# Routing of a 16-expert layer moved into the attention loop, with shared and routed experts in one block of units

## The edit

`route` is gone. A `Router` object does its work in pieces inside the attention loop: logits for each image as soon as its `y_t` is there; choices, counts and places for three batches of four images at fixed steps of the loop; the two comparison tables for eight images on GpSimd, and their products on TensorE. The fourth batch and the tables of the last eight images are done during the first three shared units, which now run ahead of the experts. The other five shared units run behind them. Gathering rows uses `row_of`; an expert's rows are scattered by GpSimd straight to the place of their (token, choice) pair in `y2_dram`, which the token stage fills with zeros, and plain loads on the sync queue bring them back for the weighted sum. The rounded part of the weights moves from VectorE to ScalarE, the remainder from GpSimd to VectorE; the expert loop is written out, not rolled. Shared weights are loaded and split near the end of attention.

```diff
 def attend(...):
+    ROUTE = [dict(shift=(r, 4), prob=(r, 6), first=(r, 7), taken=(r + 1, 0), second=(r + 1, 1), chosen=(r + 1, 2),
+                  sums=(r + 2, 3), place=(r + 2, 5), again=(r + 2, 6), rows=(r + 3, 0), slot=(r + 3, 1),
+                  gates=(r + 3, 2))
+             for k in range(router.INSIDE) for r in [BI * k + 6]]
+    HOTS = {w + 9: w for w in range(router.LISTED)}
+    LISTS = {w + 10: w for w in range(router.LISTED)}
...
+                        w = u - 1                                  # tensor, step i == 1
+                        if real(w):
+                            pe.wait_ge(yt_ready, w + 1)
...
+                            for q in range(QT):
+                                last = product(psum[Z][:, S + q * E:S + (q + 1) * E],
+                                               [(y_t[:, dt, QT * P * w + q * P:QT * P * w + (q + 1) * P], router.rw[:, dt])
+                                                for dt in range(DT)])
+                            last.then_inc(lg_ps, 1)
...
+class Router:
+    BATCH, INSIDE, LISTED, BY_POOL = 4, 3, 8, 12
...
+    def hot_rows(self, eng, G, w, buf, done):
+        ps, cs = self.rows_of[buf]
+        eng.wait_ge(self.slot_ready, w // self.BATCH + 1)
+        for m, t in itertools.product(range(2), range(self.QT)):
+            tile = self.QT * w + t
+            G.tensor_scalar(ps[:, m, t], self.iota_p, self.pmod[:, m, tile:tile + 1], None,
+                            ALU.is_equal).then_inc(done, 1)
+            G.tensor_scalar(cs[:, m, t], self.iota_s, self.column[:, m, tile:tile + 1], self.ids[:, m, tile:tile + 1],
+                            ALU.is_equal, ALU.mult).then_inc(done, 1)
...
+        for n, (m, t) in enumerate(itertools.product(range(2), range(self.QT))):      # list_rows
+            ins = self.nc.tensor.matmul(bank, ps[:, m, t], cs[:, m, t], start=(start and n == 0),
+                                        stop=(stop and n == last))
...
 def experts(...):
+    UNITS = ([("s", n) for n in range(FIRST)] + [("e", n) for n in range(E)]      # FIRST = 3
+             + [("s", n) for n in range(FIRST, T // 4)])
...
+                        if (i, j) == (FIRST - 1, 2):               # vector
+                            dve.wait_ge(router.list_ps, T // router.QT)
+                            router.indices(link, list_bank, pair_of[:], row_of[:], rows_ready)
...
+            def send(n):                                           # gpsimd
+                for s in range(NS):
+                    pool.wait_ge(yb_ready, R[unit_of(n)] * n + s // 2 + 1)
+                    G.indirect_dma_start(y2_dram,
+                                         bass.IndirectOffsetOnAxis(ap=pair_of[:, NS * n + s:NS * n + s + 1], axis=0),
+                                         yb[:, s], None).then_inc(sent[n % 2], 16)
...
+            for t in range(T):                                     # sync, behind the last scatter
+                if t >= YG:
+                    sp.wait_ge(comb, 2 * (t - YG) + 2)
+                sp.dma_start(yg[:, t % YG], y2_v[t]).then_inc(yg_in[t % YG], 16)
```

More of the change, by code:

```diff
@@ L8 @@
+import itertools
 import math
@@ L42, in start, with make_tokens @@
         self.base, self.k = base, 0
[L45 to L75, removed]
+def make_tokens(nc, x, log_dt, inv_A_real, A_imag, B_ri, ident, bank_all, psum, h_dram, weights, router, y2_dram):
     C, S, N, _ = x.shape
@@ L670, in _ @@
             pool.wait_ge(pool_const, 4)
-            fill(va[:, :, :, :, DH:DH + 1], 1.0)
+            fill(va[:, :, :, 0:17 * NH].rearrange("p n t (h r) -> p n t h r", h=NH)[:, :, :, :, DH:DH + 1], 1.0)
             def deviation(which, stat, n):
@@ L734, in _ @@
                     GT(ht, ht, y[:], ALU.add).then_inc(r_done, 1)
+                if c in HOTS:
+                    need(pool, router.list_ps, HOTS[c])
+                    router.hot_rows(pool, nc.gpsimd, HOTS[c], 0, router.rows_hot)
+                for k, at in enumerate(ROUTE):
+                    if at["chosen"][0] == c:
+                        pool.wait_ge(router.picked, k + 1)
+                        need(pool, router.sums_ps, k)
+                        router.count(pool, link, nc.gpsimd, k)
             pool.wait_ge(r_done, C)
@@ L828, in _ @@
                         o_copy(c, 0)
+                    for k, at in enumerate(ROUTE):
+                        if at["shift"] == (c, i):
+                            router.exponentials(act, k)
+                        if at["sums"] == (c, i - 1):
+                            act.wait_ge(router.sums_ps, k + 1)
+                            router.copy_places(sums_bank())
+                    if (c, i) == (C + 1, 3):
+                        act.wait_ge(sw_loaded, 64)
+                        for whole, high, low in shared_w.pieces(0, *shared_w.shared()):
+                            A_(high, whole, ACT.Copy).then_inc(sw_high, 1)
         @block.vector
@@ L960, in _ @@
                         row_stats(c + 5)
+                    if i == 4 and c in LISTS:
+                        w = LISTS[c]
+                        dve.wait_ge(router.list_ps, w + 1)
+                        need(dve, list_added, w)
+                        need(dve, m_copied, min(2 * c + 3, 2 * C))
+                        need(dve, router.pos_ready, sum(at["sums"] <= (c, i) for at in ROUTE))
+                        router.add_rows(list_bank(w), w).then_inc(list_added, 1)
+                    for k, at in enumerate(ROUTE):
+                        if at["shift"] == (c, i):
+                            router.shift(dve, link, k)
+                        if at["prob"] == (c, i):
+                            router.probabilities(dve, link, k)
+                            dve.wait_ge(router.prob_ready, k + 1)
+                        if at["first"] == (c, i):
+                            router.match(link, 0)
+                        if at["taken"] == (c, i):
+                            router.take(link, 0)
+                        if at["second"] == (c, i):
+                            router.strike(link)
+                            router.match(link, 1)
+                        if at["chosen"] == (c, i):
+                            router.take(link, 1)
+                            dve.nop().then_inc(router.picked, 1)
+                        if at["place"] == (c, i):
+                            dve.wait_ge(router.pos_ready, k + 1)
+                            router.places(link, 0)
+                        if at["again"] == (c, i):
+                            router.places(link, 1)
+                        if at["rows"] == (c, i):
+                            router.rows_in_tile(link, k)
+                        if at["slot"] == (c, i):
+                            router.slots(link, k)
+                        if at["gates"] == (c, i):
+                            router.gates(dve, link, k)
+                    if (c, i) == (C + 1, 4):
+                        dve.wait_ge(sw_high, 3)
+                        for whole, high, low_ in shared_w.pieces(0, *shared_w.shared()):
+                            TT(low_, whole, high.bitcast(F32), ALU.subtract)
         @block.tensor
@@ L1146, in _ @@
                             need(pe, yt_ready, u)
+                            need(pe, router.lg_ready, u)
+                            need(pe, router.pos_ready, sum(at["sums"] <= (c, i) for at in ROUTE))
+                            need(pe, list_added, sum(h <= c for h in LISTS))
                             o_transposed(t, 1, Z)
@@ L1197, in pieces, with experts, is_expert, unit_of @@
                 (rdn[0:r, f], dn[0:r, 0, f], dn[0:r, 1, f])]
-def route(nc, router_w, router_b, ident, psum, y_t, slots, slot_of, gate, weights, CAP):
-    D, E = router_w.shape
-    DT = D // P
+def experts(nc, weights, router, ident, psum, h_tok, y_t, y_dram, y2_dram, out):
+    E, D, F, CAP = weights.E, weights.D, weights.F, router.CAP
+    DT, FT = weights.DT, weights.FT
+    FW = [min(P, F - P * f) for f in range(FT)]
     T = y_t.shape[2] // P
-    NCH = T // 4
+    NTOK = T * P
     NS = CAP // P
[L1215 to L1220, removed]
+    FIRST = 3
+    TAIL = router.INSIDE
+    LIST_AT = {(0, 1): (8,), (0, 2): (9,), (1, 0): (10,), (1, 2): (11,), (2, 0): (14,), (2, 1): (15,)}
+    LIST_AFTER = {0: (12, 13)}
+    BUFFER = {8: 0, 9: 1, 10: 0, 11: 1, 12: 2, 13: 0, 14: 1, 15: 2}
+    gate = router.gate
+    XB0, GB, UB, DB = 0, 2, 4, 6
+    V, A_, G = nc.vector, nc.scalar.activation, nc.gpsimd
+    TT, STT = V.tensor_tensor, V.scalar_tensor_tensor
+    mm = nc.tensor.matmul
+    PARTS = ((0, 0), (1, 0), (0, 1))
+    XB = -(-DT * NS // 4)
+    YG = 8
+    UNITS = ([("s", n) for n in range(FIRST)] + [("e", n) for n in range(E)]
+             + [("s", n) for n in range(FIRST, T // 4)])
+    NU = len(UNITS)
+    def is_expert(i):
+        return 0 <= i < NU and UNITS[i][0] == "e"
+    def unit_of(n):
+        return FIRST + n
+    NT = [NS if is_expert(i) else 4 for i in range(NU)]
```

(142 more changed lines are left out.)

1050 lines of the change are left out of this document (504 added, 546 removed).

## What the kernel has to compute

```python
h = tokens(log_dt, inv_A_real, A_imag, B_ri, x)              # (16, 256, 256)
h = h + attention(layernorm(h))                              # 16 heads of 16
y = layernorm(h).reshape(4096, 256)
probs = softmax(y @ router_w + router_b)                     # 16 experts
vals, idx = top_k(probs, 2); vals /= sum(vals) + 1e-9
pos = place of each (token, choice) pair in its expert's list, pairs in order of token
within = pos < 640
expert_inputs[idx, pos] = y[token] * within
expert_outputs = silu(e_in @ w_gate) * (e_in @ w_up) @ w_down   # F = 352
out = y + shared_mlp(y) + sum over the 2 choices of vals * within * expert_outputs[idx, pos]  # + h
```

## The kernel as it stood

| | before |
|---|---|
| median of 3 runs | 985.98 us (982.84 to 989.57) |
| profiled execution's own time | 987.02 us, its span 985.0 us |
| PE, DVE, POOL, ACT busy | 81%, 68%, 49%, 42% |

### Its profile

The page is one execution under the profiler, slowest core; times in us unless marked ns, Lnnn a source line. Parts: engine busy times, 40 slices in busy tenths (PEclk is TensorE's granted clock), DMA queues, the critical chain, the costliest instruction groups (busy, mean ns, idle before and its releaser), DMA issues. The chain is left out here.

```text
span 985.0 us, 19227 instructions
## 1 busy us (share of the span) xinstructions
PE 800.4 (81%) x7017; PEld 678.7 (69%) x7017; DVE 667.8 (68%) x1219; ACT 414.6 (42%) x869; POOL 480.8 (49%) x558
## 2 busy tenths in 40 slices
PE   3255368999999999989452489999999899879997
PEld 2255366677777777755212388999899899868886
DVE  6999346788888888782269456546646646527777
ACT  4211121677777777766110034434434434423331
POOL 1998222344554545232404645545545645247762
PEclk9566775899999999999775589999999999989999
DMA  4022479577576667720300243344344444033443
GB/s 144 12 56 66 114 104 161 77 100 109 80 109 112 87 100 113 96 47 23 110 1 0 47 113 107 123 128 140 118 129 141 116 123 150 28 96 114 132 128 97
DMA packets 95345, 94.88 MB, mean 96 GB/s; under 512 B 25192, under 2 KB 90408, under 8 KB 95272
## 3 DMA queue, kind: packets, MB, share of 16 engines
q1 hardware_dynamic: 87928, 74.62, 35.5%
q0 software_dynamic: 6912, 18.88, 7.2%
q10 hardware_dynamic: 432, 0.39, 0.2%
HBM read 45.01 MB, written 23.07 MB: 69 GB/s over the span
## 5 line engine op out<-in xcount | busy, mean ns | idle before, releaser
L880 DVE TENSOR_REDUCE mx<-bank 128x2 f32<-128x512 f32 x256 | 164.8, 686 | 43.4 <-PE bank L1004 43.1
L1545 PE MATMUL bank<-xt,egu 128*128 128x320 f32 (+1 forms) x1152 | 186.7, 317 | 4.2 <-DVE xt L1665 3.0
L1545 PEld LDWEIGHTS bank<-xt,egu 128*128 128x128 f32 (+1 forms) x1152 | 172.3, 183 | 5.1 <-issue 3.6
L823 ACT ACTIVATE pr<-bank 128x512 f32<-128x512 f32 x256 | 139.4, 598 | 39.3 <-PE bank L1008 39.1
L1630 ACT ACTIVATE sg<-bank 128x320 f32<-128x320 f32 (+3 forms) x120 | 56.1, 468 | 195.7 <-PE bank L1545 195.7
L1698 DVE TENSOR_TENSOR hf<-bank,sg 128x320 f32<-128x320 f32 (+3 forms) x120 | 63.4, 528 | 107.5 <-ACT sg L1630 104.5
L1004 PE MATMUL bank<-ks,qs 48*128 48x256 f32 x512 | 102.6, 320 | 11.1 <-DVE mx L880 8.0
L1686 DVE TENSOR_TENSOR hid<-hf,hid 128x320 fp32r<-128x320 f32 (+3 forms) x120 | 105.8, 882 | 0.5
L1008 PE MATMUL bank<-qs,ks 50*128 50x256 f32 x512 | 98.9, 310 | 2.1 <-ACT pr L823 2.1
L1004 PEld LDWEIGHTS bank<-ks,qs 48*128 48x128 f32 x512 | 73.5, 196 | 36.4 <-issue 15.1
L1752 POOL DMA_INDIRECT xg<-y_scratch,slots x80 | 80.3, 1004 | 27.0 <-issue 21.0
(11 more groups left out here) (206 smaller groups left out, 1443.8 us busy)
## 6 DMA issues: line engine op xcount, KB each, us to landing
ks<-qk SPq DMA_DIRECT2D x96, 128.0 KB, 5.2
qs<-qk SPq DMA_DIRECT2D x93, 128.0 KB, 4.2
expert_rows_scratch<-yb SPq DMA_DIRECT2D x16, 640.0 KB, 3.3
raw<-in_L_ffn_w_gate_dram SPq DMA_DIRECT2D x16, 352.0 KB, 3.3
raw<-in_L_ffn_w_up_dram SPq DMA_DIRECT2D x16, 352.0 KB, 3.8
h_scratch<-h_out SPq DMA_DIRECT2D x32, 128.0 KB, 2.8
y_scratch<-y SPq DMA_DIRECT2D x16, 256.0 KB, 2.8
raw<-in_L_ffn_w_down_dram SPq DMA_DIRECT2D x16, 256.0 KB, 3.9
```

The costliest lines, as they stand in the source:

```text
L823: A_(pr[:, 2 * (i % 4) + k].rearrange("p t s -> p (t s)"), psum[S2B + k], ACT.Exp, scale=SCALE).then_inc(p_ready, 1)
L880: nc.vector.tensor_reduce(mx[:, :, 2 * j + k], psum[S1B + k].rearrange("p (t s) -> p t s", t=QT), AX.X, ALU.max).then_inc(s1_max, 1)
L1545: last = mm(psum[bank + k][0:FW[f], 0:cw], gu_w(b, l, dt, g, f), x_view(b, r)[:, dt, c0:c0 + cw], start=(m == 0), stop=(m == 3 * DT - 1))
```

## Forecast, written ahead of the run

TensorE was taken to bound attention and the experts, with a VectorE and GpSimd routing chain on the path between. The terms 985 - 85 + 20 + 8 + 10 - 5 gave 933 us; predicted 930 us, range 902 to 955 us.

## Timing with the edit

New time over old: 0.9517, so faster.

The changed kernel takes 940.34 us (median of 6 runs, 934.79 to 942.01) against 986.12 us (median of 6); the ratio is 0.9517, with a 95% interval of 0.9488 to 0.9545. The profiled execution, 933.0 us of span, is the fastest of these: its span is 52.0 us under that of the kernel before, while the medians differ by 45.8 us. What follows divides the 52.0 us.

What follows compares the result with a forecast made beforehand.

Steps and rivals of the forecast that it cites:

- stretch between attention and experts, less what is left in it: Between attention and the first expert: three shared units fill the routing time, up to 85 us go; first gather leaves 8 us.
- attention longer: In attention: TensorE is full, so added list and logit products and stalls from the longer VectorE chain cost 20 us.
- experts: In the experts: GpSimd no longer splits weights, VectorE and ScalarE take that over; 5 us gained from better order.
- shared units and weighted sum at the end: At the end: VectorE's 31.0 us weighted sum must fit beside four shared units instead of seven; 10 us lost.
- The price: In attention: 64 list products took 14.4 us, 413 ns each at half clock; added products at most 41 us, about half at full clock.
- The way to a slower kernel: In attention: VectorE becomes the limit, each of 16 images costs about 5 us more, about 1,000 us in all; slower given 0.05.

## Review

### Why the prediction came out, and which steps missed

The forecast was 930 us, between 902 and 955 (its terms add up to 933); 940.34 us were measured. The gain has two main causes of about the same size. First, routing no longer stands between attention and the experts as a stretch of its own: the 84.4 us from the end of attention (the last `y_t`) to the first expert product became 60.1 us with 33.6 us of shared units in it, so 57.9 us left the path; attention took 30.1 us of that back and the end 4.8 us, which leaves 23 us. Second, the 16 experts take 29.0 us less, mostly because TensorE no longer waits for rows that VectorE splits late; with only the splitting of the weights moved to other engines, in the kernel before, 21 us went. The forecast gave the first cause 47 us and the second 5. That the sum came out was luck: the terms were far off and cancelled.

| term | forecast | measured in the spans |
|---|---|---|
| stretch between attention and experts, less what is left in it | -85 + 8 = -77 | -57.9 (60.1 - 33.6 - 84.4) |
| attention longer | +20 | +30.1 |
| experts | -5 | -29.0 |
| shared units and weighted sum at the end | +10 | +4.8 (33.6 - 28.8) |
| sum | -52 | -52.0 |

The spans are those of the two profiled executions; by the medians the gain is 45.8 us, so the two sums agree better than the times do.

*The stretch.* Right in kind, but 8 us were forecast to be left in it, and 26.5 us are (60.1 less 33.6). The step that failed took the last batch's routing to be hidden but for the gather. The changed kernel from the end of attention to the first expert product:

```profile
512.67:517.59 4.92, 1.89 (x9) 1.81 (x9) 1.37 (x2) 1.26 (x2) 2.43 (x3) 0.50 0.28 87
517.59:562.48 44.89, 43.59 (x248) 36.55 (x248) 35.51 (x105) 15.31 (x24) 23.09 (x32) 0.96 0.13 41
562.48:572.78 10.30, 2.66 (x11) 1.89 (x11) 2.07 (x4) 1.58 (x3) 7.86 (x9) 0.64 0.36 110
```

The first shared unit starts 4.9 us after attention. The units then take 44.9 us instead of 33.6, with TensorE busy 43.6: the second half of the products that make the list of tokens, which the forecast put at nothing, runs between the units' own (64 records, eight in 0.85 us), and the first unit runs partly at a granted clock of 0.50 (12 products in 4.55 us at first, 2.8 us later). The first gather and the turning of its rows hold TensorE for the last 10.3 us. With no shared unit ahead of the experts the last batch's routing and the gather took 45 us by themselves, and the kernel 952.45 us, 12.8 us more than the changed one. There attention ended at 511.8 us and the stretch was 47.8 us, so routing inside the loop by itself saved 36.6 us of the stretch and cost 29.2 us of attention, 7.4 us net; running the units ahead gave more than that.

*Attention.* The mechanism was right, the size was not: 20 us were forecast, and the added products took 27.4 us, nearly the whole of the 30.1 us. With 13.4 us of them left out, attention ended 12.7 us earlier. The price was misread twice. It took the mean duration of a list product, 413 ns at a granted clock of 0.50; but these durations overlap, and 64 of them kept TensorE busy 14.4 us, 0.225 us each. And it took the products to stay as they were, while `hot_p` and `tok_col` were fp32r tables and the new ones are f32: the trace has 64 records for 64 products before, and 64 records for 32 products now. One record costs the same (40 took 8.84 us at a clock of 0.50, where no unit ran ahead), so a product costs twice as much. Too high a price per record and too few records cancelled in part. The way to a slower kernel, VectorE becoming the limit of attention, did not come: it is busy 237.77 of 280 us in attention, 4 us more than before.

*The experts.* This step failed most: 5 us were forecast, 29.0 us measured. That GpSimd stops splitting weights was seen, but put down as 5 us of better order. In the kernel before, a VectorE operation that reads two tiles from SBUF took 3.19 us instead of 0.48 us once in every expert, beside GpSimd's 3.23 us of making the weights' remainder; the next expert's rows were split late, and TensorE waited 20.1 us in all. With the rounding moved to ScalarE and the remainder to VectorE, and the order of units, routing and turns kept, the kernel before took 967.18 us, 21 us less, and the operation a mean of 479 ns. The row was in reach: the same operation showed a mean of 885 ns from 600 to 940 us and 685 ns on larger tiles at the end, where GpSimd only issues transfers. The Trainium skill, page "SBUF — State Buffer", section "SBUF: two separate sides", says that VectorE and GpSimd share one pair of ports under an exclusive lock and that an operation of VectorE with two SBUF inputs blocks against a GpSimd operation that reads SBUF; the trace of the kernel before agrees, 3.19 us beside 3.23 us. With GpSimd's remainder of the gate and up weights put back into the changed kernel, early in GpSimd's order, the kernel took 942.75 us, 3 us more with overlapping intervals: the same operation again takes 3.01 us once in an expert, but TensorE waits only 2.3 us for VectorE in all the experts. So the changed kernel also leaves room for the long operation; whether by the order of the turns, the rounding on ScalarE or the loop written out is open. So is what takes one expert from 17.42 us, with only the splits moved, to 17.01 us in the changed kernel.

*The end.* Right, mechanism included: 10 us were forecast because VectorE's weighted sum of the expert rows would no longer fit beside the last units, and it does not. In the changed kernel VectorE is busy 42.9 of 45 us from 876 to 921 us, and TensorE 35.0. With one of the two expert rows of each token left out of the sum, the kernel took 924.92 us, 15 us less, with all transfers kept. The 4.8 us in the table also hold a pause of 4.5 us between the two blocks of before that is gone, so the loss itself is near 9 us.

### What to carry to other kernels

Work moved beside a full TensorE costs nearly all of its product time: 13.4 us of products left out gave 12.7 us. Small products are priced by the busy time of the nearest row, divided by the number of products, and not by its mean duration, because durations overlap (64 of 413 ns in 14.4 us); and the number of records for one product has to be counted, as it can change with the type of the tables. Work run ahead to hide a chain gains less than its own length where the chain has products for the same engine and a wait at its end: here 33.6 us of shared units lengthened the stretch by 12.3 us. What it leaves for the end may become the next limit: in all, the units run ahead made the kernel 12.8 us faster. In a loop with VectorE and GpSimd, look for a VectorE operation whose mean is far above that of the same operation elsewhere, then for the wait that it makes on another engine. Moving the GpSimd operation removed that wait here.

### What the runs showed of the hardware

A GpSimd `tensor_tensor` of 128x1408 took 3.23 us in the kernel before, and the same on VectorE 1.62 us in the kernel with only the splits moved. The Trainium skill, page "GPSIMD Engine Reference", section "Engine selection", calls GpSimd about twice as slow for operations with two inputs; the trace agrees. The comparison tables (128x128, one input and a scalar per partition) took 607 ns on GpSimd and 281 ns on VectorE in the changed kernel, so GpSimd was the longer way also there; with no shared unit ahead of the experts, the tables of four images are 21 us of the chain.

A product of f32 tables appears as two records in these traces, one of fp32r tables as one. A record with 80 moving columns cost 0.225 us (fp32r) and 0.221 us (f32) at a granted clock of 0.50, and 0.106 us (f32, eight in 0.85 us) at 1.00. In attention a product of two f32 records kept TensorE busy 0.24 us with 16 moving columns (60 in 14.6 us) and 0.32 us with 80 (32 in 10.3 us).
